# Decoder layer, cross attention: kept context loaded in two halves, a layer norm's last link split

## The chip, the cores and the metric

The kernel runs on one core of one Trainium2 chip as one launch. The metric is the device time of that launch in microseconds: three runs of the kernel before gave 1792.96 us in the median (1792.01 to 1793.77 us). The core's engines are named PE (TensorE), DVE (VectorE), ACT (ScalarE), POOL (GpSimd) and SP (SyncE, which here only issues transfers). Transfers issued by SP and by POOL show up as two queues, q1 and q0.

## The reference, cut to what matters

```python
x = _layernorm(x + attn(x))            # self attention, 16 heads of 64, x is (8, 224, 512)
x = _layernorm(x + xattn(x, ctx))      # ctx is (8, 750, 384)
x = _layernorm(x + ffn(x))

def xattn(x, context):
    q = split_heads(x @ Wq)            # 512 -> 1024
    k = split_heads(context @ Wk)      # 384 -> 1024
    v = split_heads(context @ Wv)
    attn = softmax(einsum('bhid,bhjd->bhij', q, k) * 64 ** -0.5)
    return merge(einsum('bhij,bhjd->bhid', attn, v)) @ Wo + bo
```

Everything is fp32. The kernel writes each fp32 operand as a high and a low part and multiplies in three passes, so most steps have a `_hi` and a `_lo`.

## The kernel before, in words

**Stages.** Self attention, cross attention and feed forward follow each other. In each of the two attention stages the 16 heads are worked in two groups of eight (`GROUPS`); the loop over groups is outside, the loop over the 8 batches inside. Both cross-attention groups need the transposed and split rows `ca_xt` and context `ca_ct` of a batch. Group 0 computes them, and SP stores them to memory (`xt_kept`, `ct_kept`, lines 1415 to 1424); for group 1 they are only loaded back. `ca_ct` exists once in on-chip memory, so the context of the next batch can be loaded only when its last reader of this batch is done.

**Orders.** Nothing is scheduled automatically. Each engine has strings of step names that are worked through in order (`ORDERS`, `turn`), and semaphores are waited for where a step needs another engine. A + behind a name means the step belongs to the next batch. In cross attention `Kpa` is the projection of keys for head pair p and half a of the context (line 1724), `Vvj` that of values for block j (line 1736), `Sp.c` the scores of a pair (line 1760), `Th.c` the transpose of a head's weights (line 1774), `Oh` the weighted values (line 1788), `Yc` the output projection (line 1799). On POOL `Nh.c` normalises a head's weights (line 1542, one call), `Bp` splits a pair's output (lines 1547 to 1551), `FR`, `FC` and `FT` round a piece of the feed-forward weights (lines 1586 to 1596), `L` refines a layer norm's root (lines 1574 to 1578), `KX` loads the kept rows (line 1601) and `KC` the kept context (line 1609).

**The kept context.** `KC` stands at the end of POOL's order: it waits for the stores of both halves, for the projections `K31` and `V15` of the next batch (the last readers of `ca_ct`), and then issues two transfers from POOL, keys 0 to 377 (1134 KB) and 378 to 749 (1116 KB). Each has its own semaphore (`kept_ctx_in`). On PE the first reader of the first half is `K00`, the first reader of the second half `K01`; between them stands `V00`. There are eight such loads: in the last two batches of group 0 (contexts 0 and 1) and in the first six batches of group 1. The last seven run by the second order string, the first by the first string.

**From self to cross attention.** The last batch of self attention and the first of cross attention are interleaved by the strings in `layers`. On DVE `E0` to `E14` are the links of the layer norm of the last but one batch (`layernorm_link`, lines 906 to 926); `E14` scales both halves of the rows `sa_y` (line 926, two instructions). SP waits for both (`y_done`) before it stores these rows (line 361), and `Y0` (line 904) waits for that store because it writes `sa_y` again. `Ip` inverts a pair's sums (line 887), `Dp` normalises its output (lines 894, 895), `CT`, `XT` and `Q` write the low parts of context, rows and queries (lines 1997, 1991, 2001), `wn` a piece of the weights (line 1984). PE's `K00` for the first batch needs the bank that `Q0` on DVE empties.

Of the kernel before, what the change touches and what calls it, by code (L numbers as in the profile page):

```python
# [69 lines left out]
def counter(b, g, steps, ahead=0):  # L70

    return lambda per, k: b * per + ((g * steps + ahead) * per + k)
# [45 lines left out]
def self_attention(nc, ctx, at, psum, shared, x, norm_w, Wq, Wkv, Wo, q_gamma, k_gamma, acc, x1, ff_weights, ff_sum, ff_mean, ff_scale):  # L118

    B, N, DM = x.shape  # L120
# [4 lines left out]
    KC = DM // P  # L125
# [170 lines left out]
    def drained_count(u, at):  # L296
        return at(plan.uses[slot[u]], plan.nth[u] + 2)
# [535 lines left out]
    def vector(dve):  # L833
# [72 lines left out]
        def layernorm_link(link, b, rows=range(2)):  # L906

            at = counter(b, 0, B)
            if link:
                dve.wait_ge(ln_own, at(LN_LINKS, link))  # L910
            if link == 0:
                for c in range(2):
                    dve.wait_ge(drained[slot[f"Y{c}"]], drained_count(f"Y{c}", counter(b, 1, B)))
                dve.bn_stats(stats[:, 0, :], y[:, 0, :])
                dve.bn_stats(stats[:, 1, :], y[:, 1, :]).then_inc(ln_own, 1)
            elif link == 1:
                dve.memset(rs[:, :], 0.0)
                dve.bn_aggr(mv[:, 0, :], stats[:, 0, :])
                dve.bn_aggr(mv[:, 1, :], stats[:, 1, :]).then_inc(ln_own, 1)
            elif link == 2:  # L920
                dve.tensor_scalar(ln_var, mv[:, :, 1], LN_EPS, None, ALU.add).then_inc(ln_own, 1)
            elif link < LN_LINKS:
                rsqrt_link(dve, link - 3, ln_var, rs[:, :], ln_newton).then_inc(ln_own, 1)
            else:
                for c in rows:
                    dve.tensor_scalar(y[:, c, :], y[:, c, :], mv[:, c, 0:1], rs[:, c:c + 1], ALU.subtract, ALU.mult).then_inc(y_done, 1)
# [54 lines left out]
        def do(name, g, b, at):  # L981
            if name == "G":
                mean_squares(at)
            elif name[0] == "F":
                if g:
                    link, _, half = name[1:].partition(".")
                    layernorm_link(int(link), b, [int(half)] if half else range(2))
            elif name[0] == "X":
                transposed_x(name, at)
            elif name[0] == "T":  # L990
                transposed_qk(g, name, at)
            elif name[0] == "H":
                head_norms(name[1:], at)
            elif name[0] == "N":
                invert_norms(int(name[1]), int(name[3:]), at)
            elif name[0] in "QK":
                scale_some(name, at)
            else:
                {"V": values_lo, "I": invert_sums, "D": normalise, "Y": add_residual}[name[0]](int(name[1]), at)
# [30 lines left out]
        def mean_magnitudes():  # L1030
            dve.wait_ge(ff_total, 1)
            dve.tensor_scalar(ff_mean[:, :], bank["P2"][:, 0:NW], 1.0 / (P * WN), 1e-5, ALU.mult, ALU.max).then_inc(ff_meaned, 1)
            dve.wait_ge(ff_meaned, 1)
            dve.reciprocal(ff_scale[:, :], ff_mean[:, :]).then_inc(ff_scaled, 1)

        def last(name):
            if name == "total":
                mean_magnitudes()
            elif name[0] == "E":
                layernorm_link(int(name[1:]), B - 2)  # L1040
            else:
                do(name, GROUPS - 1, B - 1, counter(B - 1, GROUPS - 1, B))

# [18 lines left out]
def cross_attention(nc, ctx_mem, mem, psum, shared, sa_free, sa_projected, sa_stage_free, ff_scaled, x1, ctx, Wq, Wk, Wv, Wo, bo, acc, x2, ff_held, ff_weights, ff_ternary, ff_scale):  # L1062

    B, N, DM = x1.shape
    _, S, CD = ctx.shape
# [5 lines left out]
    KC, CC = DM // P, CD // P  # L1071
    R = N // 2
    J = 126
# [4 lines left out]
    JH = JC // 2  # L1078
# [16 lines left out]
    def steps(order):  # L1095

        return [(name.rstrip("+"), name.endswith("+")) for name in order.split()]

    def sem(name):
        return ctx_mem.enter_context(nc.semaphore("ca_" + name))  # L1100
# [26 lines left out]
    ct = in_early("ct", [P, 2, CC, S], F32R)  # L1127
    ct_hi, ct_lo = ct[:, 0], ct[:, 1]
    xt_kept = nc.dram_tensor("xt_kept", [B, P, 2, KC, N], F32, kind="Internal").ap()
    ct_kept = nc.dram_tensor("ct_kept", [B, P, 2, CC, S], F32, kind="Internal").ap()  # L1130
# [104 lines left out]
    def order_of(b, g):  # L1235

        return {(0, B - 1): 1, (1, B - 2): 2}.get((g, b), g) if isinstance(b, int) else g

    def step_of(b, g):

        n = order_of(b, g)
        if n == 2 or g < n:
            return Step(plans[n], lambda per, k: k)
        return Step(plans[n], lambda per, k: b * per + (g * per + k))
# [25 lines left out]
    ct_stored = [sem("ct_stored0"), sem("ct_stored1")]  # L1270
    kept_x_in = sem("kept_x_in")
    kept_ctx_in = [sem("kept_ctx_in0"), sem("kept_ctx_in1")]
# [265 lines left out]
    def gpsimd(pool):  # L1538
# [5 lines left out]
        def split_output(p, at, st):  # L1544
# [7 lines left out]


        ORDERS = [steps("""N4.1 N5.1 FR0 B1 FC0 N6.0 N7.0 FT0 N6.1 N7.1 A FR1 B2 FC1 N0.0+ N1.0+ FT1 KX N0.1+ N1.1+ FR2 B3 FC2
                           N2.0+ N3.0+ FT2 N2.1+ N3.1+ L B0+ N4.0+ N5.0+ KC"""),
                  steps("""N4.1 N5.1 FR0 B1 FC0 N6.0 N7.0 FT0 N6.1 N7.1 A FR1 B2 FC1 N0.0+ N1.0+ FT1 KX N0.1+ N1.1+ FR2 B3 FC2
                           N2.0+ N3.0+ FT2 N2.1+ N3.1+ L B0+ N4.0+ N5.0+ KC"""),
                  steps("""N4.1 N5.1 B1 N6.0 N7.0 N6.1 N7.1 B2 N0.0+ N1.0+ N0.1+ N1.1+ B3 N2.0+ N3.0+ N2.1+ N3.1+ B0+ L N4.0+
                          N5.0+""")]

# [39 lines left out]
            pool.wait_ge(st("Q3").filled, st("Q3").nth_filled)  # L1600
            pool.dma_start(xt[:, :, :, :], xt_kept[n].rearrange("o p t k n -> (o p) t k n")).then_inc(kept_x_in, 16)

        def load_kept_context(n, st):
            for a in range(2):
                pool.wait_ge(ct_stored[a], 16 * B)
            for u in ("K31", "V15"):
                pool.wait_ge(st(u).filled, st(u).nth_filled)
            for keys, loaded in zip((slice(0, JH * J), slice(JH * J, S)), kept_ctx_in):
                pool.dma_start(ct[:, :, :, keys], ct_kept[n, :, :, :, keys].rearrange("o p t k n -> (o p) t k n")).then_inc(loaded, 16)

        def do(name, at, st):
            if name[0] == "N":
# [4 lines left out]
        def step(g, b, at, ahead, chunk=None, kept=None):  # L1617
            st = step_of(b, g)
            for name, next_batch in ORDERS[order_of(b, g)]:
                if name[0] == "K":  # L1620
                    if kept is not None:
                        {"X": load_kept_x, "C": load_kept_context}[name[1]](kept, st)
                elif name[0] == "F":
                    if chunk:
                        {"R": round_weights, "C": clip_weights, "T": ternary_weights}[name[1]](int(name[2]), chunk)
                elif name == "A":
                    if not g:
                        add_bias(b)
                elif name == "L":
                    if g:  # L1630
                        refine_rsqrt(b)
                else:
                    do(name, ahead if next_batch else at, st)
# [522 lines left out]
def rsqrt_link(dve, link, x, y, t):  # L2156

    if link == 0:
        return dve.tensor_scalar(t.bitcast(I32), x.bitcast(I32), 1, None, ALU.logical_shift_right)
    if link == 1:  # L2160
        return dve.tensor_scalar(y.bitcast(I32), t.bitcast(I32), -1.0, RSQRT_GUESS, ALU.mult, ALU.add)
    if link % 3 == 2:
        return dve.tensor_tensor(t, x, y, ALU.mult)
    if link % 3 == 0:
        return dve.scalar_tensor_tensor(t, t, -0.5, y, ALU.mult, ALU.mult)
    return dve.scalar_tensor_tensor(y, t, 1.5, y, ALU.add, ALU.mult)
# [563 lines left out]
def layers(nc, base, held, x, ctx_768, norm_w, Wq, Wkv, Wo, q_gamma, k_gamma, xWq, xWk, xWv, xWo, bo, acc1, x1, acc2, x2, weights,  # L2730
# [3 lines left out]
    with ExitStack() as ctx:  # L2734
# [17 lines left out]
        def turn(order, last, first):  # L2752

            for name in order.split():
                if name.endswith("+"):
                    first(name[:-1])
                else:
                    last(name)
# [44 lines left out]
        @block.vector  # L2803
        def _(dve):
            first, rest = ca.vector(dve)
            ff_first, ff_rest = ff.vector(dve)
            last = sa.vector(dve)
            turn("""E0 E1 E2 E3 E4 E5 E6 E7 E8 E9 E10 E11 E12 E13 I0 D0 E14 I1 D1 I2 D2 CT00+ XT0+ w0+ I3 D3 XT1+ CT01+ w1+ total w2+
                    w3+ Y0 CT02+ CT10+ w6+ Y1 Q0+ CT11+ CT12+ F0 F1 F2 F3 F4 F5 K00+ F6 F7 F8 F9 K01+ F10 F11 F12 M0.0+ M1.0+
                    K10+ R0.0+ R1.0+ K11+ Q1+ F13 F14.0 K20+ M0.1+ M1.1+ K21+ R0.1+ R1.1+ Q2+ T0.0a+ T0.0b+ T1.0a+ T1.0b+ M2.0+  # L2810
                    M3.0+ Q3+ F14.1 V00+ R2.0+ V01+ R3.0+ V02+ V03+ T0.1a+ T0.1b+ T1.1a+ T1.1b+ M2.1+ V04+ M3.1+ V05+ R2.1+
                    R3.1+ K30+ O0+ V10+ O1+ K31+ V11+ T2.0a+ T2.0b+ T3.0a+ T3.0b+ M4.0+ V12+ V13+ M5.0+ V14+ R4.0+ V15+ R5.0+""", last, first)
            rest(ff_first)
            ff_rest()
# [47 lines left out]
```

## Time and profile before

| What | Value |
|---|---|
| median of three runs | 1792.96 us (1792.01 to 1793.77) |
| the profiled execution's own time | 1794.0 us |
| its span, first to last instruction | 1792.2 us |
| mean granted TensorE clock | 0.994 of full |
| busy share: PE, DVE, ACT, POOL | 98%, 78%, 66%, 62% |
| chain that ended last, by engine | PE 77%, DVE 8%, POOL 5%, DMA 4%, ACT 3%, issue 2% |
| DMA entry of that chain | `ca_ct<-ct_kept`, 3% of the span |
| loads of kept context | 8 of 1134 KB and 8 of 1116 KB, median 8.2 and 10.3 us to landing |

PE is busy nearly all the time, so its few idle stretches are what a change of order can win. The chain that ended last runs back from the last instruction through whatever released each step; a transfer stands in it with its whole duration, while what PE lost there is only the idle time in front of the instruction that waited. The span is 1.8 us shorter than the execution's own time, and the profiled execution is 1.04 us above the median of the runs.

### The profile page before, as it was taken

The numbers are of one execution on the slowest core, as the hardware profiler recorded it, in microseconds if no ns is written. First come the engines' busy times: TensorE is split into PE (matmuls) and PEld (weight loads), VectorE is DVE, ScalarE is ACT, GpSimd is POOL, SyncE is SP. The second block draws the span as 40 slices with busy tenths as digits, with TensorE's granted clock in tenths as the row PEclk, the third lists the DMA queues.
The fourth block names the chain that finished last, engine by engine and source line by source line (L and its number), as shares of the span: only waits on it lengthen the run. The fifth ranks groups of instructions, "written<-read, shape, count | busy, mean of one in ns | idle before, by whom it ended". The sixth has DMA issues, their size and how long they took to land.

```text
span 1792.2 us, 37462 instructions
## 1 busy us (share of the span) xinstructions
PE 1749.8 (98%) x13957; PEld 1473.0 (82%) x13957; DVE 1402.9 (78%) x3220; ACT 1184.2 (66%) x2691; POOL 1109.4 (62%) x1250
## 2 busy tenths in 40 slices
PE   8999999999998999999999999999999999989997
PEld 7777777787877999999999999899899899975443
DVE  6777778787888777777777788777777787788886
ACT  6878887766765666666666666656566566665774
POOL 3433445754656586786686655578787778652454
PEclk9999999999999999999999999999999999999999
DMA  6222323111105422432432433414314323525553
GB/s 207 77 67 87 102 77 114 52 32 42 53 22 170 153 87 91 153 99 80 153 102 76 158 104 90 113 49 117 94 59 116 97 64 99 130 49 132 147 133 96
DMA packets 141107, 176.82 MB, mean 99 GB/s; under 512 B 63884, under 2 KB 99088, under 8 KB 140928
## 3 DMA queue, kind: packets, MB, share of 16 engines
q1 hardware_dynamic: 122392, 138.15, 25.8%
q0 software_dynamic: 14656, 28.92, 5.9%
q10 hardware_dynamic: 3880, 7.35, 1.4%
q8 instruction: 114, 1.87, 0.4%
q14 instruction: 65, 0.53, 0.1%
HBM read 109.25 MB, written 50.46 MB: 89 GB/s over the span
## 4 chain that ended last, share of the span: by engine, by line
PE 77%; DVE 8%; POOL 5%; DMA 4%; ACT 3%; issue 2%; ACTq 0%; DVEq 0%; POOLq 0%
PE att_ps_T L552 6%; PE att_ps_P L1736 5%; PE att_ps_SA L1760 5%; PE att_ps_SB L612 4%; PE att_ps_P L1724 4%; PE att_ps_P L552 4%; PE att_ps_P L1788 4%; PE att_ps_SB L600 3%; PE att_ps_O L1724 3%; PE att_ps_T L1724 3%; DMA ca_ct<-ct_kept 3%; PE att_ps_T L1736 3%; PE att_ps_P L1774 2%; PE att_ps_SA L2470 2%; PE att_ps_O L1736 2%; PE att_ps_P L1799 2%
## 5 line engine op out<-in xcount | busy, mean ns | idle before, releaser
L1542 POOL TENSOR_TENSOR ca_pr<-ca_pr,ca_rec 112x750 f32<-112x750 f32 x256 | 366.7, 1453 | 181.9 <-DVE ca_rec L2022 179.0
L423 POOL TENSOR_TENSOR sa_p_lo<-sa_pr,sa_p_hi 112x448 fp32r<-112x448 f32 x128 | 146.7, 1160 | 208.6 <-ACT sa_p_hi L718 207.7
L1907 ACT ACTIVATE ca_big<-att_ps_P 126x384 fp32r<-126x384 f32 (+1 forms) x254 | 105.3, 449 | 64.5 <-PE att_ps_P L1774 62.5
L1901 ACT ACTIVATE ca_pr<-att_ps_SA,ca_nmax 112x750 f32<-112x750 f32 x128 | 113.5, 887 | 17.7 <-DVE ca_nmax L2018 6.8
L2027 DVE TENSOR_TENSOR ca_big<-att_ps_P,ca_big 126x384 fp32r<-126x384 f32 (+1 forms) x254 | 120.1, 501 | 5.6 <-ACT ca_big L1907 5.3
L887 DVE RECIPROCAL sa_sums<-sa_sums 128x224 f32<-128x224 f32 x64 | 99.1, 1548 | 31.2 <-ACT sa_sums L727 30.9
L2018 DVE TENSOR_REDUCE ca_nmax<-att_ps_SA 112x1 f32<-112x752 f32 x128 | 119.3, 932 | 1.2 <-PE att_ps_SA L1760 1.2
L2018 DVE TENSOR_REDUCE ca_nmax<-att_ps_SB 112x1 f32<-112x752 f32 x128 | 119.3, 932 | 0.0
L1736 PE MATMUL att_ps_P<-ca_w_hi,ca_ct 128*126 128x256 f32 x558 | 113.9, 283 | 0.0
L1901 ACT ACTIVATE ca_pr<-att_ps_SB,ca_nmax 112x750 f32<-112x750 f32 x128 | 113.0, 883 | 0.2 <-DVE ca_nmax L2018 0.2
L1774 PEld LDWEIGHTS att_ps_P<-att_ident,ca_pr 64*126 64x126 f32 (+1 forms) x1524 | 85.6, 138 | 13.5 <-issue 8.9
L1774 PE MATMUL att_ps_P<-att_ident,ca_pr 64*126 64x64 f32 (+1 forms) x1524 | 93.1, 223 | 3.2 <-DVE ca_big L2027 2.3
L1760 PE MATMUL att_ps_SA<-ca_k_hi,ca_q_hi 64*112 64x376 f32 x256 | 94.0, 367 | 0.5 <-issue 0.5
L1788 PE MATMUL att_ps_P<-ca_big,ca_v_st 126*128 126x448 f32 (+1 forms) x390 | 93.9, 377 | 0.6 <-DVE ca_big L2027 0.6
L1760 PE MATMUL att_ps_SB<-ca_k_hi,ca_q_hi 64*112 64x376 f32 x256 | 93.9, 367 | 0.0
L1736 PEld LDWEIGHTS att_ps_P<-ca_w_hi,ca_ct 128*126 128x126 f32 x558 | 90.7, 187 | 2.0
L1591 POOL TENSOR_SCALAR ca_stage<-ca_stage 128x688 f32<-128x688 f32 x36 | 90.5, 2513 | 3.1
L1760 PE MATMUL att_ps_SB<-ca_k_hi,ca_q_lo 64*112 64x376 f32 x256 | 85.0, 332 | 0.0
L1760 PE MATMUL att_ps_SA<-ca_k_hi,ca_q_lo 64*112 64x376 f32 x256 | 84.9, 332 | 0.0
L1760 PE MATMUL att_ps_SA<-ca_k_lo,ca_q_hi 64*112 64x376 f32 x256 | 84.8, 331 | 0.0
L1760 PE MATMUL att_ps_SB<-ca_k_lo,ca_q_hi 64*112 64x376 f32 x256 | 84.7, 331 | 0.0
L1724 PE MATMUL att_ps_P<-ca_ct,ca_w_hi 128*128 128x376 f32 x306 | 79.9, 342 | 2.1 <-DMA ca_ct<-ct_kept 1.7
(365 smaller groups left out, 6608.5 us busy)
## 6 DMA issues: line engine op xcount, KB each, us to landing
ct_kept<-ca_ct SPq DMA_DIRECT2D x8, 1134.0 KB, 9.1
ca_ct<-ct_kept POOLq DMA_DIRECT2D x8, 1134.0 KB, 8.2
ct_kept<-ca_ct SPq DMA_DIRECT2D x8, 1116.0 KB, 12.5
ca_ct<-ct_kept POOLq DMA_DIRECT2D x8, 1116.0 KB, 10.3
sa_xin<-in_x_dram SPq DMA_DIRECT2D x16, 448.0 KB, 3.8
xt_kept<-ca_xt SPq DMA_DIRECT2D x8, 896.0 KB, 5.2
ca_xt<-xt_kept POOLq DMA_DIRECT2D x8, 896.0 KB, 5.1
ternary<-ca_stage SPq DMA_DIRECT2D x36, 172.0 KB, 1.9
```

The source lines that it names most:

```text
L423: pool.tensor_tensor(p_lo[:, h % NB, :], pr[:, h % NB, :], f32(p_hi[:, h % NB, :]), ALU.subtract).then_inc(p_split, 1)
L552: mm = pe.matmul(ps(u)[0:R, :], xs[:, k, c * R:c * R + R], ws[i][:, k, :], start=(n == 0), stop=(n == len(passes) - 1))
L1542: pool.tensor_tensor(w, w, rec[:, h % PB, c:c + 1].to_broadcast([R, S]), ALU.mult).then_inc(norm_done, 1)
L1724: mm = pe.matmul(st(u).bank[:, 0:SH], ws[:, k, p * P:p * P + P], cs[:, k, a * S1:a * S1 + SH], start=(n == 0), stop=(n == len(todo) - 1))
L1736: mm = pe.matmul(st(u).bank[0:J, 0:VC], cs[:, k, J0[j]:J0[j] + J], ws[:, k, vh * VC:vh * VC + VC], start=(n == 0), stop=(n == len(todo) - 1))
L1760: mm = pe.matmul(psum[scores_slot(h)][0:R, BANK * half:BANK * half + SH], qs[of, p, c * R:c * R + R], ks[of, p, half * S1:half * S1 + SH], ...
L1774: mm = pe.transpose(to.bank[0:J, j * width:j * width + width], pr[rows, h % PB, c, J0[j]:J0[j] + J], ident[rows, rows])
L1788: mm = pe.matmul(to.bank[:, 0:2 * N], v_st[0:JN[j], j, h, :], big[0:JN[j], h % 2, j, :, :].rearrange("s l n -> s (l n)"), start=(j == 0), ...
L1901: act.activation(pr[:, h % PB, c, :].rearrange("r (a s) -> r a s", a=2), two_halves(psum[slot]), ACT.Exp, bias=nmax[:, h % PB, c:c + 1], a ...
L1907: act.activation(weights_view(h, c, x, False), blocks_view(source.bank, x), ACT.Copy).then_inc(t_hi_done, 1)
L2018: dve.tensor_reduce(nmax[:, h % PB, c:c + 1], both, AX.XY, ALU.max, negate=True).then_inc(max_done, 1)
L2027: dve.tensor_tensor(weights_view(h, c, x, True), blocks_view(source.bank, x), f32(weights_view(h, c, x, False)), ALU.subtract).then_inc(so ...
```

## The change

In the second order string of POOL, which the last batch of group 0 and the first six of group 1 use, the load of the kept context is taken apart. The first half (`KC0`) is issued before `N4.0`, behind the store of its half, `K31` and `V12`; the second (`KC1`) between `N4.0` and `N5.0`, behind its store, `K31` and `V15`. In the first string both stay at the end. On DVE the link `E14` is split: `E14.0` scales the first half of the rows where `E14` stood, `E14.1` the second half later, behind `I1`, `D1`, `I2`, `D2`, `CT00`, `XT0` and `w0`.

```diff
-                layernorm_link(int(name[1:]), B - 2)
+                link, _, half = name[1:].partition(".")
+                layernorm_link(int(link), B - 2, [int(half)] if half else range(2))
...
-                           N2.0+ N3.0+ FT2 N2.1+ N3.1+ L B0+ N4.0+ N5.0+ KC"""),
+                           N2.0+ N3.0+ FT2 N2.1+ N3.1+ L B0+ N4.0+ N5.0+ KC0 KC1"""),
...
-                           N2.0+ N3.0+ FT2 N2.1+ N3.1+ L B0+ N4.0+ N5.0+ KC"""),
+                           N2.0+ N3.0+ FT2 N2.1+ N3.1+ L B0+ KC0 N4.0+ KC1 N5.0+"""),
...
-        def load_kept_context(n, st):
-            for a in range(2):
-                pool.wait_ge(ct_stored[a], 16 * B)
-            for u in ("K31", "V15"):
+        def load_kept_context(a, n, st):
+            pool.wait_ge(ct_stored[a], 16 * B)
+            for u in (("K31", "V12"), ("K31", "V15"))[a]:
                 pool.wait_ge(st(u).filled, st(u).nth_filled)
-            for keys, loaded in zip((slice(0, JH * J), slice(JH * J, S)), kept_ctx_in):
-                pool.dma_start(ct[:, :, :, keys], ct_kept[n, :, :, :, keys].rearrange("o p t k n -> (o p) t k n")).then_inc(loaded, 16)
+            keys = (slice(0, JH * J), slice(JH * J, S))[a]
+            pool.dma_start(ct[:, :, :, keys], ct_kept[n, :, :, :, keys].rearrange("o p t k n -> (o p) t k n")).then_inc(kept_ctx_in[a], 16)
...
-            turn("""E0 E1 E2 E3 E4 E5 E6 E7 E8 E9 E10 E11 E12 E13 I0 D0 E14 I1 D1 I2 D2 CT00+ XT0+ w0+ I3 D3 XT1+ CT01+ w1+ total w2+
+            turn("""E0 E1 E2 E3 E4 E5 E6 E7 E8 E9 E10 E11 E12 E13 I0 D0 E14.0 I1 D1 I2 D2 CT00+ XT0+ w0+ E14.1 I3 D3 XT1+ CT01+ w1+ total w2+
```

How the instructions stand on POOL around one of the seven loads of the second string, with what each waits for: before first, then the change, whose line numbers are one higher. `ca_pr` is a head's weights, the two or three rows above a load are the split of a pair's output.

```order
L1578 TENSOR_TENSOR ca_rs<-ca_rs,ca_newton 112x2 [waits ca_rs_own]
L1547 TENSOR_TENSOR ca_o_126<-ca_o_126,ca_tmp 128x224 [waits ca_rs_own,ca_drained_O]
L1549 TENSOR_TENSOR ca_o_hi<-ca_o_126,att_zero 128x224 [waits ca_o_summed]
L1551 TENSOR_TENSOR ca_o_lo<-ca_o_126,ca_o_hi 128x224 [waits ca_o_hi_done]
L1542 TENSOR_TENSOR ca_pr<-ca_pr,ca_rec 112x750 [waits ca_rec_done] x2
L1609 DMA ca_ct<-ct_kept 128x6x378 [waits ca_filled_P1,ca_filled_O,ca_ct_stored1,ca_ct_stored0]
L1609 DMA ca_ct<-ct_kept 128x6x372
L1542 TENSOR_TENSOR ca_pr<-ca_pr,ca_rec 112x750 [waits ca_rec_done] x2
```

```order
L1579 TENSOR_TENSOR ca_rs<-ca_rs,ca_newton 112x2 [waits ca_rs_own]
L1548 TENSOR_TENSOR ca_o_126<-ca_o_126,ca_tmp 128x224 [waits ca_rs_own,ca_drained_O]
L1550 TENSOR_TENSOR ca_o_hi<-ca_o_126,att_zero 128x224 [waits ca_o_summed]
L1552 TENSOR_TENSOR ca_o_lo<-ca_o_126,ca_o_hi 128x224 [waits ca_o_hi_done]
L1609 DMA ca_ct<-ct_kept 128x6x378 [waits ca_filled_P0,ca_filled_P1,ca_ct_stored0]
L1543 TENSOR_TENSOR ca_pr<-ca_pr,ca_rec 112x750 [waits ca_rec_done]
L1609 DMA ca_ct<-ct_kept 128x6x372 [waits ca_filled_O,ca_filled_P1,ca_ct_stored1]
L1543 TENSOR_TENSOR ca_pr<-ca_pr,ca_rec 112x750 [waits ca_rec_done] x3
```

The first transfer has moved ahead of two calls of the normalisation, the second ahead of one; both calls now stand behind a transfer's wait.

On DVE at the passage from self to cross attention, before and then the change, whose line numbers are three higher from line 1040 on:

```order
L926 TENSOR_SCALAR sa_y<-sa_y,sa_mv,sa_rs 112x512 [waits sa_ln_own]
L926 TENSOR_SCALAR sa_y<-sa_y,sa_mv,sa_rs 112x512
L887 RECIPROCAL sa_sums<-sa_sums 128x224 [waits sa_sums_done]
...
L895 TENSOR_TENSOR sa_o_86<-att_ps_SB,sa_sums 64x224
L1997 TENSOR_TENSOR ca_ct<-att_ps_P,ca_ct 128x378 [waits ca_ct_hi_done]
L1991 TENSOR_TENSOR ca_xt<-att_ps_P,ca_xt 128x448 [waits ca_xt_hi_done]
L1984 SCALAR_TENSOR_TENSOR ca_w_lo_100<-ca_raw_99,ca_w_hi_98 128x512 [waits ca_w_hi_done]
L887 RECIPROCAL sa_sums<-sa_sums 128x224 [waits sa_sums_done]
```

```order
L926 TENSOR_SCALAR sa_y<-sa_y,sa_mv,sa_rs 112x512 [waits sa_ln_own]
L887 RECIPROCAL sa_sums<-sa_sums 128x224 [waits sa_sums_done]
...
L895 TENSOR_TENSOR sa_o_86<-att_ps_SB,sa_sums 64x224
L2000 TENSOR_TENSOR ca_ct<-att_ps_P,ca_ct 128x378 [waits ca_ct_hi_done]
L1994 TENSOR_TENSOR ca_xt<-att_ps_P,ca_xt 128x448 [waits ca_xt_hi_done]
L1987 SCALAR_TENSOR_TENSOR ca_w_lo_100<-ca_raw_99,ca_w_hi_98 128x512 [waits ca_w_hi_done]
L926 TENSOR_SCALAR sa_y<-sa_y,sa_mv,sa_rs 112x512 [waits sa_ln_own]
L887 RECIPROCAL sa_sums<-sa_sums 128x224 [waits sa_sums_done]
```

The second scaling of `sa_y` has moved from ahead of the second pair's reciprocal to ahead of the fourth pair's.

## Rows read from the trace of the kernel before

**Rows 1.** Waits of PE from 1150 to 1620 us: us in total, times, longest
```profile
PE att_ps_T L1724 <- DMA ca_ct<-ct_kept: 2.3, 3, 1.1
PE att_ps_P L1724 <- DMA ca_ct<-ct_kept: 1.7, 2, 1.5
```

**Rows 2.** Chain that ended last: `Y0` of three batches of group 1 (start, us)
```profile
1194.99 2.78 PE att_ps_P L1799 x12
...
1258.57 2.78 PE att_ps_P L1799 x12
...
1516.65 2.78 PE att_ps_P L1799 x12
```

**Rows 3.** Timeline of PE: end of `V00` and `K01`, second, third and sixth load
```profile
1164.10 0.28 PE L1736 MATMUL att_ps_O<-ca_w_hi,ca_ct 128*126 128x256 f32 x1
1164.22 0.51 PE L1724 MATMUL att_ps_P<-ca_ct,ca_w_hi 128*128 128x376 f32 x2
...
1227.29 0.28 PE L1736 MATMUL att_ps_O<-ca_w_hi,ca_ct 128*126 128x256 f32 x1
1227.70 0.41 PE L1724 MATMUL att_ps_P<-ca_ct,ca_w_hi 128*128 128x376 f32 x1
...
1417.82 0.58 PE L1724 MATMUL att_ps_T<-ca_ct,ca_w_hi 128*128 128x376 f32 x2 [0.36 <-DMA ca_ct<-ct_kept]
...
1422.16 0.41 PE L1724 MATMUL att_ps_P<-ca_ct,ca_w_hi 128*128 128x376 f32 x1 [1.49 <-DMA ca_ct<-ct_kept]
```

**Rows 4.** Timeline of all engines around the third load
```profile
1211.71 0.33 PE L1724 MATMUL att_ps_P<-ca_ct,ca_w_lo 128*128 128x376 f32 x1
...
1212.67 0.74 POOL L1551 TENSOR_TENSOR ca_o_lo<-ca_o,ca_o_hi 128x224 fp32r<-128x224 f32 x1
...
1213.37 3.01 POOL L1542 TENSOR_TENSOR ca_pr<-ca_pr,ca_rec 112x750 f32<-112x750 f32 x2
...
1213.72 0.33 SPq L1438 DMA_DIRECT2D x<-ca_res  x1
...
1213.90 0.28 PE L1736 MATMUL att_ps_O<-ca_w_hi,ca_ct 128*126 128x256 f32 x1
...
1216.33 1.74 POOL L1609 DMA_DIRECT2D ca_ct<-ct_kept  x2
...
1222.73 0.27 PE L1774 MATMUL att_ps_T<-att_ident,ca_pr 64*126 64x64 f32 x1
```

**Rows 5.** Stretches around the third load; the last three columns: granted clock, DMA share, GB/s
```profile
1214.00:1216.60 2.60, 2.60 (x36) 2.48 (x36) 1.38 (x5) 1.28 (x4) 2.60 (x3) 1.00 0.59 183
1216.60:1217.60 1.00, 1.00 (x20) 0.90 (x16) 1.00 (x3) 0.35 (x2) 1.00 (x2) 1.00 0.00 0
1217.60:1227.30 9.70, 9.70 (x90) 9.14 (x89) 8.01 (x17) 7.04 (x17) 6.52 (x8) 1.00 1.25 321
```

**Rows 6.** Timeline of DVE at the passage to cross attention
```profile
558.14 2.07 DVE L926 TENSOR_SCALAR sa_y<-sa_y,sa_mv,sa_rs 112x512 f32<-112x512 f32 x2
560.13 1.54 DVE L887 RECIPROCAL sa_sums<-sa_sums 128x224 f32<-128x224 f32 x1
...
562.67 1.55 DVE L887 RECIPROCAL sa_sums<-sa_sums 128x224 f32<-128x224 f32 x1 [0.17 <-ACT sa_sums L727]
...
574.26 0.68 DVE L904 TENSOR_TENSOR sa_y<-att_ps_SB,sa_res 112x512 f32<-112x512 f32 x1
...
577.68 0.37 DVE L2001 TENSOR_TENSOR ca_q_lo<-att_ps_T,ca_q_hi 128x224 fp32r<-128x224 f32 x1
```

**Rows 7.** Line 926, whole run: min, median and max ns
```profile
L926 DVE TENSOR_SCALAR sa_y<-sa_y,sa_mv,sa_rs x4: 779/1182/1373, 558.1 to 598.8; 112x512 f32<-112x512 f32 x4
```

**Rows 8.** Stretches of the passage: length, PE, PEld, DVE, ACT, POOL busy, clock, DMA
```profile
557.00:563.00 6.00, 2.55 (x19) 2.02 (x18) 5.70 (x9) 5.76 (x13) 5.76 (x6) 1.00 0.46 140
563.00:570.40 7.40, 6.31 (x27) 5.27 (x26) 7.24 (x12) 4.91 (x11) 6.23 (x9) 0.54 0.61 188
570.40:578.10 7.70, 6.76 (x42) 5.49 (x40) 7.67 (x12) 2.03 (x5) 7.50 (x6) 1.00 0.00 1
```

**Rows 9.** Queue of SP and PE at the passage: store, next issue behind it, `K00`
```profile
560.24 0.33 SPq L361 DMA_DIRECT2D x<-sa_y  x1
563.42 0.82 SPq L1399 DMA_DIRECT2D ca_stage<-in_L_xattn_Wo_dram  x2
...
578.31 0.57 PE L1724 MATMUL att_ps_T<-ca_ct,ca_w_hi 128*128 128x376 f32 x2 [1.15 <-DVE ca_q_lo L2001]
```

More of the change, by code:

```diff
@@ L1621, in step @@
                     if kept is not None:
-                        {"X": load_kept_x, "C": load_kept_context}[name[1]](kept, st)
+                        if name == "KX":
+                            load_kept_x(kept, st)
+                        else:
+                            load_kept_context(int(name[2]), kept, st)
                 elif name[0] == "F":
```

## The prediction

> **What bounds the kernel now.** I read the busy shares first: PE is busy 98% of the span, so only its idle stretches and its clock can be won. Next the chain that ended last: outside PE its largest entry is the transfer of kept context with 3% of the span. That share must not be taken for a price. The chain counts a transfer whole; what PE lost is the idle time in front of `K00` and `K01`, which the view of waits gives as 4.0 us in five places [rows 1].
>
> The spacing of the steps gives the loss more fully. From one `Y0` to the next, five steps of group 1 take 321.66 us, and the first of them 63.58 us [rows 2]. In that first step `K00` did not wait, and `K01` began 0.41 us behind the last matmul of `V00`; at the second load, whose data were there in time, it was 0.12 us [rows 3]. So the first step lost 0.29 us to the second half, an undisturbed step is 63.29 us, and the five together lost 321.66 − 5 × 63.29 = 5.21 us. The worst is the step of the sixth load, where `K00` shows 0.36 and `K01` 1.49 us [rows 3].
>
> The other place is the passage from self to cross attention. From the third reciprocal, which waited for ACT, to the low part of the first queries DVE runs without a gap worth a row [rows 6], and PE's `K00` then waits 1.15 us for exactly that low part [rows 9]. DVE is the bound there, for some 15 us.
>
> **The load, part by part.** At the third load, which the others repeat, POOL ends the split of a pair at 1213.41, normalises two heads for 3.01 us and issues both transfers at 1216.33, in 1.74 us [rows 4]. One normalisation is then 1.5 us and one issue 0.87 us.
>
> `KC0` comes up at 1213.41. Its waits are over: `K31` ends at 1212.04 [rows 4], `V12` lies before it, the store is old. It is issued 2.92 us earlier than before. `N4.0` follows at 1214.28, `KC1` at 1215.78; the last reader `V15` ended at 1214.18 [rows 4], so it does not wait either, and is issued 1.42 us ahead of the old 1217.20. `N4.0` ends 0.9 us later than before, `N5.0` at 1218.15, 1.8 us later. Behind both waits stand these two calls, and behind them POOL's next step; the first who needs a result is PE's `T4.0` at 1222.73 [rows 4], so 4.6 us cover the delay. If that cover went, each microsecond would land on PE. The number of instructions, transfers and bytes is the same. The first load keeps its place behind `N5.0`, and both it and the second were in time already, so I put them at nothing.
>
> What the earlier issue is worth depends on the transfers' data. Before, the queues carry a store of rows until 1216.6, then nothing for 1.0 us, then 321 GB/s for 9.70 us, until the second half lands [rows 5]. The kept context shares these 9.70 us with transfers that SP issues once that store has landed. First bytes come 1.27 us behind the issue (1217.60 less 1216.33), so now at 1214.7. They fill the gap, but meet the store. Counting all bytes of both stretches, 3.11 and 0.48 MB, of which 0.13 MB move before 1214.7, the rest at 321 GB/s ends at 1225.5 instead of 1227.3. That is 1.8 us earlier even if the second half lands last of all. The first half leads by 2.92 us, and its part of the waits goes.
>
> `K01` then needs its half earlier by its own wait plus what `K00` lost before it: 0.29 us in the first step, and at most 1.85 us, in that of the sixth load. So 1.8 us covers all but about 0.1 us there; with some scatter I leave 0.2 us. **Loads: −5.0 us.** The bounds are 0, if nothing lands earlier (first rival), and −5.2, all of it. I take the value near the upper end, since the idle 1.0 us and the half-filled 2.60 us before it are in the rows.
>
> A rule speaks against the gain. The Trainium skill, "DMA: Bandwidth & Descriptors", section "Issuing engines are not separate DMA queues", says that transfers issued by different engines run on the same 16 DMA engines and interleave. The 321 GB/s with four transfers in flight [rows 5] fit that. By the rule the first half and the store slow each other, and −5.0 stands; without it the full lead of 2.92 us would count, and the sum would hold −5.2.
>
> What is late next: the store of rows, which meets the first half, and with it what SP issues behind it. These are needed by POOL's rounding of weights and by the next `Y0`, not by PE in this stretch.
>
> **The split link.** Before, `E14` takes 2.07 us for two instructions [rows 6], 1.03 us each. `E14.0` alone frees DVE at 559.2; `I1` needs ACT's sums, and can start at most 0.9 us earlier. This brings nothing: the next pair's reciprocal waits for ACT at 562.67 in any case [rows 6]. So the saved microsecond becomes idle time, and `E14.1` is put into the stretch that has none: DVE is busy 7.24 of 7.40 and 7.67 of 7.70 us [rows 8]. All that follows, the fourth pair, `XT1`, `CT01`, the weights, `Y0`, `Y1`, `Q0`, comes one instruction later, and `K00` with it. Bounds are line 926's own shortest and longest, 0.78 and 1.37 us [rows 7]. **Link: +1.0 us**, by the row of the very instruction.
>
> The link's store moves too. It is issued by SP at 560.24 and the queue moves on at 563.42, 3.2 us later [rows 9]. Now it starts near 568.0 and ends near 571.2. `Y0`, which overwrites the rows, stood at 574.26 [rows 6] and comes at 575.3, so 4 us cover it. Behind the store SP holds back two pieces of output weights and the next rows; the pieces belong to `w10` and `w11`, which stand behind two normalisations of the first batch on POOL, so I price this at nothing.
>
> **Sum.** −5.0 + 1.0 = −4.0 us. Against the profiled execution's own 1794.0 us that gives 1790.0; against the median, 1792.96, it gives 1789.0. The profiled execution is 1.04 us above the median, and part of that should be longer waits for these loads, which the change takes away in any run. I take 1789.4 us, 0.2% below the median.
>
> **The rivals.**
>
> *The engines are full anyway.* If the second half lands no earlier because the same bytes go through the same queues, the wait moves from `K00` to `K01` and nothing is won: 1792.96 + 1.0 = 1794.0 us. For it: `K01`, not `K00`, was last in the third and the sixth load [rows 3], and 321 GB/s is carried without a pause [rows 5]. Against it: the idle 1.0 us before. Chance 0.13.
>
> *The link costs nothing.* If DVE's weights shorten by as much once POOL's work falls elsewhere beside them, only −5.0 remains, on 1792.96: 1788.0 us. Against it: no gap in the rows. Chance 0.16.
>
> *PE's clock stays low* (slower). After PE was busy only 2.55 of 6.00 us, the granted clock falls to a mean of 0.54 for 7.40 us, so mostly the lower level of 1.2 GHz, and is back at 1.00 (2.4 GHz) from 570.40 [rows 8]. Now the fourth pair is 1.0 us later, so PE idles in the middle of `Y0`. If the clock falls again, 6.76 us of work before `K00` [rows 8] take twice as long; less the 1.15 us of waiting that is 5.6 us. If it stays low for another 7.4 us, that costs 3.7 us more. Then 1792.96 − 4.0 + 9.3 = 1798.3 us. It decides from 7.6 us of such loss on (4.0 plus 3.6). Against it: the stretch before `K00` kept 1.00 with 0.94 us of idle time in it [rows 8], about as much as the new wait. Chance 0.06.
>
> *The order does not do what it says.* It would be so if `KC0` waited on POOL for `K31`; by the rows it comes 1.4 us after its end. Chance 0.03, near 1793 to 1794 us.
>
> **How the numbers follow.** 0.2% of 1792.96 is 3.6 us, about what a measurement of this kernel can tell from no change; faster by that means below 1789.4, slower above 1796.5. The forecast holds 0.62, halved by the line: 0.31 faster, 0.31 same. The free link adds 0.15 to faster and 0.01 to same, the full engines 0.13 and the failed order 0.03 to same, the clock 0.06 to slower. So faster 0.46, same 0.48, slower 0.06. The range runs from 1787.0 (median, all of −5.2, link free, and 0.8 for scatter) to 1792.0 (1794.0 with 3.4 us of the loads kept and 1.4 for the link); it leaves out the full engines, most of the failed order and the clock.
>
> **What would show it.** Right: POOL shows the issues apart, with one normalisation between; the waits of `K00` and `K01` for kept context are gone or below 0.3 us in total, and `Y0` follows `Y0` in 63.3 us in every step; two single rows of line 926 lie on DVE, near 558.1 and 567; and the first `K00` starts near 579.3. Wrong: the second half lands less than 1 us earlier and `K01` waits in its place; `K00` of the first batch starts at or before 578.3; or PE's granted clock is low behind 572.

## The result, and the profile after

The change made the kernel slower: 1808.97 us in the median of six runs (1802.77 to 1810.84) against 1793.92 us for the kernel before beside it, a ratio of 1.0078 (95% interval 1.0059 to 1.0096), or 11 to 17 us. The forecast was 1789.4 us, and its range ended at 1792.0.

The page of the profiled execution (1807.54 us, span 1805.8 us) shows PE still busy 97% of the span, and DMA with 7% of the chain that ended last, where it had 4%:

```profile
PE 1751.5 (97%) x13957; PEld 1474.7 (82%) x13957; DVE 1402.5 (78%) x3220; ACT 1185.1 (66%) x2691; POOL 1109.6 (61%) x1250
...
PE 70%; DVE 9%; POOL 8%; DMA 7%; ACT 3%; issue 2%; ACTq 0%; SPq 0%; POOLq 0%; DVEq 0%
...
ca_ct<-ct_kept POOLq DMA_DIRECT2D x8, 1134.0 KB, 9.8
...
ca_ct<-ct_kept POOLq DMA_DIRECT2D x8, 1116.0 KB, 12.3
```

Both halves take longer to land, 9.8 and 12.3 us for 8.2 and 10.3. The waits from 1150 to 1620 us (total, times, longest), PE's first and then POOL's, answer to [rows 1]:

```profile
PE att_ps_P L1802 <- POOL ca_o_lo L1552: 7.6, 4, 2.8
PE att_ps_P L1727 <- DMA ca_ct<-ct_kept: 6.2, 5, 2.9
...
POOL ca_stage L1587 <- DMA ca_stage<-in_L_ffn_w_down_dram: 20.7, 6, 4.8
POOL ca_stage L1587 <- DMA ca_stage<-in_L_ffn_w_gate_dram: 19.3, 5, 4.4
POOL ca_stage L1587 <- DMA ca_stage<-in_L_ffn_w_up_dram: 10.4, 4, 3.3
```

`K00` waits no more, but `K01` now waits in all five steps, and a wait is there that the kernel before did not have: `Y0` for the split of the last pair, `B3`. Before, POOL waited 16.7, 6.6 and 1.2 us for the down, gate and up weights in this stretch.

The five steps of group 1 from `Y0` to `Y0` hold the whole loss. The stretches of before and after (length, busy time of PE, PEld, DVE, ACT, POOL, then clock, DMA share, GB/s):

```profile
1194.83:1516.48 321.65, 317.25 (x2942) 293.85 (x2941) 245.61 (x541) 195.66 (x481) 254.28 (x260) 1.00 0.32 90
```

```profile
1193.86:1530.20 336.34, 322.51 (x2943) 297.19 (x2942) 245.69 (x541) 195.19 (x481) 254.31 (x261) 0.98 0.32 87
```

They take 14.69 us more. PE's idle time grew from 4.40 to 13.83 us (length less busy time), 9.43 us; the same matmuls took 5.26 us longer, because the granted clock fell. All that lies outside these steps is 1.1 us shorter.

The chain that ended last tells where `Y0` got its wait from. In the first of the five steps, that of the third load, it runs like this (start, us, what; `ternary<-ca_stage` stores a rounded piece of weights and frees the buffer):

```profile
1211.22 1.51 DVE ca_res L2075 x2
...
1212.74 3.48 DMA x<-ca_res
...
1216.60 8.90 DMA ca_stage<-in_L_ffn_w_gate_dram
...
1225.70 0.84 POOL ca_stage L1587
...
1236.13 1.88 DMA ternary<-ca_stage
1238.03 3.06 DMA ca_stage<-in_L_ffn_w_up_dram
...
1251.73 2.21 DMA ternary<-ca_stage
1253.96 4.17 DMA ca_stage<-in_L_ffn_w_down_dram
...
1258.34 0.84 POOL ca_stage L1587
...
1260.53 0.67 POOL ca_o_lo L1552
...
1261.24 0.94 PE att_ps_P L1802 x3
```

This is a loop. `Y0` gives the rows that DVE normalises; SP stores them, and because its queue is in order, the load of residual rows (which waits for that store) and the gate weights come behind it. POOL rounds gate, up and down weights one after the other through one buffer, `B3` stands behind the third of them, and the next `Y0` needs `B3`. How much room the loop had is read from POOL and PE in the kernel before:

```profile
1223.84 0.84 POOL L1586 TENSOR_SCALAR ca_stage<-ca_stage,ff_scale 128x688 f32<-128x688 f32 x1 [0.82 <-DMA ca_stage<-in_L_ffn_w_gate_dram]
...
1259.14 0.67 POOL L1551 TENSOR_TENSOR ca_o_lo<-ca_o,ca_o_hi 128x224 fp32r<-128x224 f32 x1
...
1260.49 0.40 PE L1799 MATMUL att_ps_P<-ca_w_hi,ca_o_hi 128*112 128x512 f32 x1
```

`B3` ended at 1259.81, and PE reached the first matmul of that pair at 1260.49: 0.68 us; read in the same way, the other four steps had 0.60 to 1.26 us. In the changed kernel POOL starts on the gate weights at 1225.70, before at 1223.84, with the next `Y0` 0.41 us earlier (1258.00 for 1258.41): 2.27 us later, counted from that `Y0`. `B3` ends at 1261.20, which is still 1.80 us later, more than the room. PE's timeline shows the same matmul in two steps, and the stretches behind the second (columns as above) its clock:

```profile
1261.24 0.48 PE L1802 MATMUL att_ps_P<-ca_w_hi,ca_o_hi 128*112 128x512 f32 x1 [0.99 <-POOL ca_o_lo L1552]
...
1328.99 0.48 PE L1802 MATMUL att_ps_P<-ca_w_hi,ca_o_hi 128*112 128x512 f32 x1 [2.81 <-POOL ca_o_lo L1552]
```

```profile
1323.94:1328.00 4.06, 2.25 (x11) 1.40 (x9) 2.01 (x6) 1.94 (x5) 1.81 (x3) 1.00 0.02 5
1328.00:1332.00 4.00, 3.01 (x26) 2.62 (x26) 0.92 (x2) 0.39 (x1) 3.75 (x4) 0.81 0.00 0
1332.00:1336.00 4.00, 4.00 (x35) 3.45 (x32) 3.01 (x6) 2.32 (x6) 3.92 (x3) 0.76 0.00 0
1336.00:1340.00 4.00, 4.00 (x24) 3.54 (x24) 3.43 (x11) 1.66 (x6) 3.31 (x3) 1.00 0.13 44
```

A delayed step delays the next gate load, so the later steps are longer: 64.1, 65.9, 68.8, 67.9 and 69.6 us. The clock fell three times in them: behind the waits of `Y0` at 1328.99 (2.81 us) and 1397.25 (2.23 us), and behind `K01`'s longest wait, in the fifth step:

```profile
1498.16 0.97 PE L1727 MATMUL att_ps_P<-ca_ct,ca_w_hi 128*128 128x376 f32 x2 [2.91 <-DMA ca_ct<-ct_kept]
```

### The profile page after: what moved, and what is told of

Same layout as the page of the kernel before. It is cut to its first block, busy times and chain, and to the rows that moved or that the text cites. A ratio compares the mean times of both kernels' runs of the same rounds, so it can differ in the third digit from the quotient of the medians.

```text
span 1805.8 us, 37462 instructions
## 1 busy us (share of the span) xinstructions
PE 1751.5 (97%) x13957; PEld 1474.7 (82%) x13957; DVE 1402.5 (78%) x3220; ACT 1185.1 (66%) x2691; POOL 1109.6 (61%) x1250
## 4 chain that ended last, share of the span: by engine, by line
PE 70%; DVE 9%; POOL 8%; DMA 7%; ACT 3%; issue 2%; ACTq 0%; SPq 0%; POOLq 0%; DVEq 0%
PE att_ps_T L552 7%; PE att_ps_SB L612 4%; PE att_ps_SA L1763 4%; PE att_ps_P L552 4%; PE att_ps_P L1739 4%; PE att_ps_SB L600 4%; PE att_ps_P L1791 3%; PE att_ps_P L1727 3%; PE att_ps_T L1727 3%; PE att_ps_O L1727 3%; PE att_ps_T L1739 2%; PE att_ps_SA L2473 2%; PE att_ps_P L1777 2%; PE att_ps_SA L583 2%; DMA ca_stage<-in_L_ffn_w_gate_dram 2%; PE att_ps_O L1739 2%
## 6 DMA issues: line engine op xcount, KB each, us to landing
ca_ct<-ct_kept POOLq DMA_DIRECT2D x8, 1116.0 KB, 12.3
```

## The experiments

Theory F: the early halves push back the gate load, and the loop gets longer than PE's step. Rival K: the late second half and the clock alone cost the time. Rival L: the split link does. Theory M, later: what is left of the wait for kept context is a matter of bytes in the stretch. "Five steps" is `Y0` to `Y0` as above: 321.65 us before, 336.34 us after.

**The link alone** (`e1`) and **the loads alone** (`e2`). The first has only this line of the change (and the code that reads it), the second all but this line:

```diff
-            ... I0 D0 E14 I1 D1 I2 D2 CT00+ XT0+ w0+ I3 D3 ...
+            ... I0 D0 E14.0 I1 D1 I2 D2 CT00+ XT0+ w0+ E14.1 I3 D3 ...
```

> The kernel before with the split link alone; the kept context is loaded as before. Theory F (the early halves push back SP's load of the gate weights; the loop store of rows, gate load, POOL's rounding, last split B3, next Y0 gets longer than PE's step): the link costs 0 to 1.2 us, so 1793 to 1795 us by a median of the kernel before of about 1793.5; K00 of the first batch starts as late behind E14 as in the change. Theory L (the split link and its later store of rows carry the loss): 10 us or more slower than before. The prediction on record: +1.0 us.

> The changed loads alone, the link whole. Theory F: 12 to 15 us slower than before, 1805 to 1809 us; in group 1 Y0 waits for POOL's ca_o_lo for 5 to 10 us in total, K01 for the kept context for 4 to 8 us, and POOL waits for the gate weights for over 15 us. Theory L: no slower than before, near 1788 us. The prediction on record for the loads alone: 5.0 us faster.

The link alone: 1795.36 us, ratio 1.0010 (0.9998 to 1.0021), a little above the 1793 to 1795 that I had expected. In one step of its profile `Y0` waited 1.5 us for `ca_o_lo`, without any early half: the loop has hardly room there. The loads alone: 1808.28 us, 1.0080 (1.0064 to 1.0096), with waits of 8.2 us for `ca_o_lo`, 5.9 us for the kept context and 19.2 us for the gate weights. So L falls; the loads carry the loss.

**The gate load first**, on the change (`e3`), on the kernel before (`e4`), and on the change with the link whole (`e7`). The gate weights need only the free buffer, so SP can load them before it waits for the rows:

```diff
-                    if b < WB:
+                    if b == 0:
                         load_feed_forward(s, 0)
+                    elif b < WB:
+                        pass
...
                         store_feed_forward(s, 2)
+                        if b + 1 < WB:
+                            load_feed_forward(s + 1, 0)
```

> The change, with one more move: SP loads the next step's gate weights as soon as the last ternary store has landed, ahead of the store of rows, so no longer behind it and beside the kept context. Theory F: POOL's wait for the gate weights is below 1 us in total, Y0's wait for ca_o_lo is gone, and the time is 1787 to 1792 us, 15 to 20 us less than the change. Rival K (the second half lands too late for K01 whatever SP does, and PE's clock drops for it): Y0 may be free, but K01 still waits for 4 to 7 us in group 1, and the time stays at 1797 us or above.

> Control: the kernel before with the same move of the gate load and nothing else. Theory F: the loop was not the bound before, so little changes by it; only the 344 KB leave the stretch of the kept context, which at 321 GB/s is 1.1 us, and the waits of K00 and K01 in group 1 fall from 4.0 to 1 to 2 us: 1790 to 1793 us. If the gate move alone is worth more than 4 us here, the loop bound the kernel before as well and theory F is incomplete. Rival K: no change, within 1 us of before.

> The changed loads with the gate load ahead of the store of rows, the link whole: between its neighbours in two ways. Against the run with the split link (1787.8 us) the whole link should save the 1.17 us that every split link so far took between the second pair's reciprocal and K00: 22.6 instead of 23.75 us there, 1786 to 1788 us in time. Against the control with the loads as before (1788.9 us) it shows what the early halves are worth once the loop is out of the way: by theory M 0 to 1 us; by the prediction on record what was left of K00's and K01's loss there, 2.4 us, all of it.

`e3`: 1787.82 us, 0.9969 (0.9956 to 0.9982), 21 us below the change. `e4`: 1788.92 us, 0.9972 (0.9957 to 0.9988). `e7`: 1787.45 us, 0.9968 (0.9958 to 0.9978). In none of them do `Y0` or the gate weights appear among the waits of these steps. PE's waits for kept context, `e3` first, then `e4` (`e7` has none):

```profile
PE att_ps_P L1731 <- DMA ca_ct<-ct_kept: 1.3, 1, 1.3
```

```profile
PE att_ps_P L1728 <- DMA ca_ct<-ct_kept: 1.1, 2, 1.0
PE att_ps_T L1728 <- DMA ca_ct<-ct_kept: 0.2, 1, 0.2
```

F holds and K falls: with the same early halves the loss is gone. The control gained 4.6 us (2.1 to 7.7 by its interval), more than I had allowed it, and more than the 4 us that were to show theory F incomplete. The interval reaches to both sides of that mark; with the wait of `Y0` in `e1` it speaks for a loop that binds at times in the kernel before as well, though the profile of that kernel shows no such wait. The control's five steps take 318.41 us, 3.2 less than before; another 2.2 us lie behind the last of these `Y0`, where the mean clock was 0.95 from 1590 to 1660 us in the kernel before and 1.00 in the corresponding 70 us here (1586.8 to 1656.8). Why the clock differs there was not tried, so it is open how much of the 4.6 us the move itself gave. With the loop out of the way the early halves do what they were meant to: five steps take 316.69 us in `e7` and 318.41 in `e4`, so they save 1.7 of the 2.4 us expected of them:

```profile
1194.86:1513.27 318.41, 316.97 (x2943) 293.72 (x2941) 245.37 (x541) 195.32 (x481) 253.92 (x260) 1.00 0.33 91
```

```profile
1193.88:1510.57 316.69, 316.56 (x2943) 293.80 (x2941) 245.15 (x541) 195.24 (x481) 254.52 (x261) 1.00 0.34 92
```

The first is `e4`, the second `e7`.

**The loop cut elsewhere** (`e5`): `B3` no longer stands behind the down weights.

```diff
-  ... FT1 KX N0.1+ N1.1+ FR2 B3 FC2 ...
+  ... FT1 KX N0.1+ N1.1+ B3 FR2 FC2 ...
```

> The change with B3 ahead of FR2 in POOL's second string: the last split of a pair no longer stands behind the load of the down weights, the gate load stays where it was. Theory F: the loop is cut at one place, Y0's wait for ca_o_lo (7.6 us in the change) is gone; POOL still waits for the gate weights for over 10 us, and what stands behind FR2 comes later instead: 1795 to 1802 us, at least 5 us less than the change. Rival K (the kept context alone): K01 keeps its 6 us and the time stays within 3 us of the change, 1804 us or above.

1797.97 us, 1.0019 (1.0001 to 1.0038): 11 us of the loss are gone, and with them the wait of `Y0`. POOL still waits 19.5 us for the gate weights, and PE still for the kept context:

```profile
PE att_ps_P L1727 <- DMA ca_ct<-ct_kept: 5.6, 5, 1.9
PE att_ps_O L1727 <- DMA ca_ct<-ct_kept: 0.2, 1, 0.2
```

Its five steps, with no fall of the clock in them:

```profile
1196.06:1519.91 323.85, 317.47 (x2943) 293.57 (x2941) 246.67 (x541) 195.41 (x481) 253.00 (x259) 1.00 0.33 89
```

That is 2.2 us more than before, where the change took 14.69 us more. So the loop explains most of the loss, and `K01`'s longer wait is a second cost. In `e3` and `e7`, where the 344 KB of gate weights are out of the stretch, it is 1.3 us or nothing.

**A late gate load without early halves** (`e11`), on the kernel before:

```diff
                     if b < WB:
+                        if g:
+                            sp.wait_ge(step_of(b, g)("O2").filled, step_of(b, g)("O2").nth_filled)
                         load_feed_forward(s, 0)
```

> The kernel before, kept context loaded as before and the link whole; in group 1 SP holds the gate load back until PE has filled O2, some 3 us later than before. A late gate load alone, without any early half. Theory F: the loop appears here as well: Y0 waits for POOL's ca_o_lo for 3 to 9 us in group 1, POOL's wait for the gate weights grows from 6.6 to 15 us or more, the clock drops behind those waits, and the time is 6 to 15 us above before. Rival K: the kept context is undisturbed (one transfer less beside it), so no more than 2 us slower.

1805.81 us, 1.0067 (1.0050 to 1.0083). Waits of PE and, last, of POOL:

```profile
PE att_ps_T L1726 <- DMA ca_ct<-ct_kept: 4.4, 2, 2.6
PE att_ps_P L1801 <- POOL ca_o_lo L1553: 3.9, 3, 2.5
PE att_ps_P L1726 <- DMA ca_ct<-ct_kept: 3.4, 3, 1.8
...
POOL ca_stage L1588 <- DMA ca_stage<-in_L_ffn_w_gate_dram: 20.7, 6, 4.5
```

A late gate load alone brings the wait of `Y0` and nearly the same loss, with the halves where they were. That is the plainest evidence that the late gate load is enough. But PE pays it at other places than in the change: 3.9 us at `Y0`, only 1.4 of them in the five steps (330.03 us), and 7.8 us at `K00` and `K01`, before 4.0. In the step of `K00`'s longest wait, 2.62 us, POOL issues the kept context 22.96 us behind the start of `Y0`, before 21.49; so the late weights seem to hold up POOL's later steps as well. How much of the 7.8 us that is, and how much the gate weights' traffic beside the kept context, was not separated.

**Only the first half early** (`e6`):

```diff
-  ... L B0+ KC0 N4.0+ KC1 N5.0+ ...
+  ... L B0+ KC0 N4.0+ N5.0+ KC1 ...
```

> The change with the second half behind N5.0 again: only the first half is issued early. Theory F: the gate load then meets 1134 KB less ahead of it and lands earlier, so POOL's wait for it falls from 19 us to 8 to 12 us, and half or more of the loss goes: 1795 to 1801 us. If any early half costs the whole loss (the meeting with the store of rows alone decides), 1805 us or above; if the order of the second half alone decides, 1793 us or below.

1808.49 us, 1.0075 (1.0053 to 1.0097): the whole loss, with 20.8 us of POOL's waits on the gate weights. My number was wrong: it is not the amount issued ahead of the gate load that counts. In three of the five steps the second half was issued 0.7 us behind the gate load, and this still took 9.4 to 11.2 us; in the other two it was issued 0.5 and 0.6 us ahead, and the gate load took 8.6 and 9.1 us. The second half gives nothing back if it stays behind; the first half, started beside the store of rows, is enough.

**The residual rows later**: with the gate load first and the link whole, on the changed loads (`e8`) and on those of before (`e9`); alone on the change (`e10`) and alone on the kernel before (`e12`).

```diff
-                    if g + 1 < GROUPS or b < B - 1:
+                    if g + 1 < GROUPS or WB <= b < B - 1:
                         load_residual(g, b, batch(b, g))
...
                         load_feed_forward(s, 1)
+                        if g + 1 == GROUPS:
+                            load_residual(g, b, batch(b, g))
```

> The changed loads with the gate load ahead of the store of rows, the rows of the first group (448 KB) loaded only behind the load of the up weights, and the link whole. Theory M (what is left of K01's wait is a matter of bytes in the stretch, which move at about 320 GB/s beside a store): without 448 KB the second half lands 1.4 us earlier, no wait for kept context above 0.3 us is left in group 1, every step from Y0 to Y0 takes 63.2 to 63.4 us, and the time is 1785 to 1788 us. Rival: the second half lands no earlier than the 11.3 us behind its issue of the run with the gate load first; then no change from its 1787.8 us.

> Control: the loads of the kernel before, with the same two moves on SP (gate load first, rows late). Theory M: here too the second half lands 1.2 to 1.4 us earlier (448 KB at 370 GB/s), the 2.4 us that its control with the gate load alone lost to K00 and K01 go, and the time is 1786 to 1788 us: then the early halves are worth nothing that can be told, within 1 us. If the early halves are worth what was predicted of them, this one stays 2 us or more above the other.

> The change with the rows of the first group loaded only behind the load of the up weights; the gate load keeps its place behind the store of rows. It tells whether the gate load is late because it stands behind other bytes or because it is issued behind the early halves at all. If bytes decide: 448 KB less ahead of it, at a third of the rate, are some 4 us, the gate lands 5 to 6 us behind its issue, POOL's wait for it falls below 8 us and the time is 1789 to 1794 us. If being issued behind 2250 KB of another queue decides, the gate still takes 8 us or more, and the time is 1800 us or above.

> The kernel before with one move: in group 1 the rows of the first group are loaded behind the load of the up weights. SP then issues the gate load right behind the store of rows instead of behind the wait for its landing, some 3 us earlier and 2 us ahead of the kept context, and 448 KB leave the stretch. Theory F and M: POOL's wait for the gate weights and K00's and K01's waits for the kept context are below 1 us in total, four of the five steps take 63.2 us, and the time is 1786 to 1789 us, as good as with the gate load moved as well. Rival (only a gate load ahead of the store frees the loop): waits for the gate weights of 3 us or more stay, 1790 us or above.

`e8`: 1786.99 us, 0.9964 (0.9946 to 0.9982); five steps 316.41 us. `e9`: 1787.71 us, 0.9956 (0.9936 to 0.9975); 316.54 us. No wait for kept context is left in either. As `e7` had none already, M rests on the step from `e4` to `e9`, where 1.3 us of waits go; there it holds, and the early halves are worth nothing that can be told.

`e10`: 1789.36 us, 0.9978 (0.9959 to 0.9998). Its time and POOL's 2.1 us of waits for the gate weights are those of my first case, but the load's 7.3 us lie between the two, and the run does not decide between them: without the residual rows ahead of it the gate load no longer stands behind the wait for the store. It was issued at 1214.22, 0.37 us behind the store. Counted from `Y0` that is 18.9 us for 22.7 in the change, 3.8 us earlier, and the 7.3 us are 1.7 less than the change's median. The wait in SP's queue, not only the traffic, had made it late.

`e12`: 1786.85 us, 0.9967 (0.9954 to 0.9979). Its five steps:

```profile
1192.65:1508.72 316.07, 316.07 (x2942) 293.55 (x2941) 245.01 (x541) 195.46 (x481) 255.73 (x262) 1.00 0.32 92
```

PE has no idle time left in them. One load moved on SP, with the kept context and the link as they were, gives all that can be had in these steps: 4 to 8 us less than the kernel before.

## Why the prediction was wrong

**What is late next: the failed step.** The prediction saw that the first half meets the store of rows "and with it what SP issues behind it", and closed with "These are needed by POOL's rounding of weights and by the next `Y0`, not by PE in this stretch". It followed them no further. The next `Y0` is PE's, and the chain to it had 0.68 us of room. Priced at nothing, it cost 7.6 us of waits and two of the three falls of the clock that make up the 5.26 us. That the early halves cost it by way of the gate load is shown by `e3` and `e5`; `e11` shows that a late gate load costs as much by itself. The loads alone, forecast at −5.0 us, measured 14.7 us slower than the kernel before (`e2`). It was also in no rival: the one on the other side was placed at the passage, where the clock came back as before.

**The loads, −5.0.** The sum took 321 GB/s for all bytes from 1214.7 on. Measured behind the early issue (columns as above):

```profile
1213.60:1216.60 3.00, 3.00 (x46) 2.79 (x45) 1.81 (x5) 1.26 (x5) 2.98 (x3) 1.00 0.96 236
1216.60:1225.60 9.00, 9.00 (x83) 8.44 (x83) 7.31 (x15) 6.36 (x17) 3.29 (x3) 1.00 1.19 311
1225.60:1227.30 1.70, 0.99 (x9) 0.80 (x8) 1.32 (x5) 1.59 (x5) 1.52 (x3) 1.00 0.21 51
```

While the first half and the store move together, from the first bytes on, both make 236 GB/s, less than the 285 that the store before made alone in its steady part (1214.6 to 1216.0 us); the 183 of [rows 5] is a mean over idle ends. Against 321 GB/s the first two stretches lose an estimated 0.8 and 0.3 us, and the last 0.09 MB came in over some 1.1 us, 0.8 more than at that rate: the slow end of the transfers costs about as much as the meeting with the store. This program was 1.03 us ahead of the one before at the load (its first issue at 1212.38, foreseen from before as 1213.41), and `K01` began at 1227.32 on the second half, before at 1227.70 [rows 3]. Counted from the load, the second half came 0.65 us later, not 1.8 us earlier. `K00`'s waits went, as predicted, and `K01`'s grew: 6.2 us, where `K01` had 1.7 and both together 4.0. That is what the rival "the engines are full anyway" described, and one of the signs named for a wrong forecast; but it had foreseen no loss.

**The link, +1.0: right.** DVE and `K00` at the passage, which answer to [rows 6, 9]:

```profile
556.90 1.37 DVE L926 TENSOR_SCALAR sa_y<-sa_y,sa_mv,sa_rs 112x512 f32<-112x512 f32 x1
558.40 1.55 DVE L887 RECIPROCAL sa_sums<-sa_sums 128x224 f32<-128x224 f32 x1
...
561.43 1.55 DVE L887 RECIPROCAL sa_sums<-sa_sums 128x224 f32<-128x224 f32 x1 [0.66 <-ACT sa_sums L727]
...
565.66 1.26 DVE L926 TENSOR_SCALAR sa_y<-sa_y,sa_mv,sa_rs 112x512 f32<-112x512 f32 x1
```

```profile
578.24 0.57 PE L1727 MATMUL att_ps_T<-ca_ct,ca_w_hi 128*128 128x376 f32 x2 [1.24 <-DVE ca_q_lo L2004]
```

From the reciprocal ahead of `E14` to `K00` it is 23.75 us, before 22.58; over eight profiles with the whole link 22.57 to 22.72, over six with the split one 23.75 to 23.77. The term is +1.17 us, by the foreseen way: the third reciprocal waits 0.66 us for ACT instead of 0.17, and the second scaling stands in the stretch that has no gap. The start of `K00` at 578.24 looked like the sign "at or before 578.3" for a free link; it was not, because this execution came to the passage 1.24 us earlier.

**The order** did what it said: issues at 1212.38 and 1214.71 with one normalisation between. The delay of `N4.0` and `N5.0`, priced at nothing, shows no wait.

## What to carry to other kernels

Before a transfer is issued earlier, list every transfer behind it on all queues, and follow each to the next instruction of the busiest engine, around the loop and into the next step; read the room there from the trace (here 0.68 us), since a chain that shows no wait may be a fraction of a microsecond from being the bound. On an in-order queue, a load that needs nothing should not stand behind one that waits. And when a wait for a transfer is to go, look first at what shares its stretch and could come later: here that gave more than the earlier issue, and without its risk.

## What the runs showed of the hardware

**POOL's queue, with a backlog, left SP's little.** The transfers by queue (packets, MB, share of 16 engines; q0 is POOL's, q1 SP's) in the first three microseconds or so in which both carry loads, before (1218 to 1221 us) and after (1217.8 to 1221 us):

```profile
q0 software_dynamic: 332, 0.50, 75.4%
q1 hardware_dynamic: 226, 0.43, 48.5%
```

```profile
q0 software_dynamic: 574, 0.84, 97.1%
q1 hardware_dynamic: 83, 0.17, 17.4%
```

Where both queues started together, SP's had two packets in five; where POOL's already had its halves under way, one in eight. The residual rows and the gate weights then took 7.9 and 9.0 us (medians) instead of 4.8 and 6.7. The prediction leaned on the Trainium skill, "DMA: Bandwidth & Descriptors", section "Issuing engines are not separate DMA queues", by which transfers of different engines interleave on the same 16 DMA engines: they do, but not evenly. The same page, section "Queues, rings and completion order", says that each engine takes turns between queues packet by packet; with packets as this profile counts them the shares above are not such turns. What sets them stays open.

**A store beside a load.** 236 GB/s for both together (above), where the store alone made 285; the 320 GB/s "beside a store" of `e8`'s expectation is the rate behind the store (311). Kept context with nothing beside it, in `e9`, moved at 385:

```profile
1219.00:1224.00 5.00, 5.00 (x58) 4.50 (x56) 3.31 (x9) 2.65 (x7) 4.34 (x5) 1.00 1.42 385
```

**The two scalings of `E14` took less side by side.** They took 2.07 us as a pair [rows 6]; apart they take 1.37 and 1.26 us, 0.56 us more.

**A wait cost PE more than its length.** Behind the 2.81 us at 1328.99 the clock was at 0.81 and 0.76 for 8 us, a mix of the 1.2 and 2.4 GHz levels, before it was back at 1.00. PE's 13.8 us of waits in the five steps came with 5.26 us of slower matmuls; the 4.0 us before, in shorter pieces (1.5 us at most), came with a mean of 1.00. So did the 5.6 us in `e5` (1.9 at most). The length of a wait alone does not tell: in `e11` the clock was at 0.55 from 1230.2 to 1234.0 us, behind a wait of 1.82 us, and at 1.00 behind one of 1.77 us at 1432.25.
